# Transposing and scoring the first context inside self-attention's last slots in a decoder layer

## What was changed

The two blocks become one: cross-attention's programs are called at the end of self-attention's on each engine. The 16 tiles of context 0 take banks of self-attention's ring: two tiles in each of the last slice's slots 10 to 15, and four in the tail. The first query tile's four groups of scores stand in the tail too, two ahead of the output projections, one between them and one among the transposes. The splits of the context's natural rows (act_natural, dve_natural), which all stood ahead of the first query tile or beside its scores, now stand in the first query tile's body, two after each group of probabilities, since the rows' buffers lie over self-attention's. Buffers are laid out anew so that ct_h, ct_l, the stage and the first queries lie over what the last slice no longer uses. SyncE loads the context's first pieces in the last slice's slot 7, and the first three query tiles in the slots and the tail.

```diff
+def context_tiles(s, n):
+
+    return (2 * n - 20, 2 * n - 19) if s == NS - 1 and n >= 10 else ()
+
+
...
+            yield from (("ct", tile) for tile in context_tiles(s, n))
+            if n == 7:
+                yield from (("kt", s, 3), ("qt", s, 3))
+            if n == 15 and more:
+                yield from (("kt", s + 1, 1), ("qt", s + 1, 1))
+    yield from (("ct", tile) for tile in range(12, CK))
+    s = NS - 1
+    yield from ((kind, s, t) for kind in "oy" for t in range(ST))
+    yield from (("z", s, m) for m in range(DK))
+
+
...
                 if s == NS - 1:
-                    wait_freed(sp, ("v", s, 1, ST - 1))
-                    cn_v = ctx_n.rearrange("b (t p) d -> b p t d", p=P)
+                    wait_filled(sp, ("qt", s, 3))
                     for n in range(4):
-                        sp.dma_start(stage[:, n], cn_v[0][:, 2 * n:2 * n + 2, :]).then_inc(staged[n], 16)
+                        cross.load_piece(sp, n)
+                    cross.load_q(sp, 0)
...
+            for n in range(8, 10):
+                cross.load_piece(sp, n)
+            cross.load_q(sp, 1)
+            for n in range(10, 12):
+                cross.load_piece(sp, n)
             store(NS - 1)
+            cross.load_q(sp, 2)
             store_q(NS - 1)
             sp.wait_ge(x1_stored, 16 * NS)
             sp.wait_ge(qp_stored, 16 * NS)
+            cross.sync(sp)
 
...
             copy_out(group(s, 3))
+            cross.act_turned(act, 12)
+            cross.act_turned(act, 13)
+            cross.act_query(act, 0)
+            cross.act_turned(act, 14)
+            cross.act_turned(act, 15)
             out_hi(group(s, 3))
+            cross.act_query(act, 1)
             norm2(s, 0)
             norm2(s, 1)
             turned("y", s, 0, x2t_h, y_hi)
+            turned("y", s, 1, x2t_h, y_hi)
             norm2(s, 2)
-            turned("y", s, 1, x2t_h, y_hi)
             norm2(s, 3)
             turned("y", s, 2, x2t_h, y_hi)
             turned("y", s, 3, x2t_h, y_hi)
+            cross.act_exps(act)
             for m in range(DK):
                 query(s, m)
+            cross.act(act)
...
             inverse(group(s, 3), 0)
+            cross.dve_turned(dve, 12)
+            cross.dve_query(dve, 0)
+            cross.dve_turned(dve, 13)
             inverse(group(s, 3), 1)
-            for t in range(3):
+            cross.dve_turned(dve, 14)
+            cross.dve_turned(dve, 15)
+            for t in range(ST):
                 residual(s, t)
                 spread2(s, t)
+                if t == 1:
+                    cross.dve_query(dve, 1)
+                    cross.dve_maxima(dve, 0)
+                    cross.dve_maxima(dve, 1)
             turned("y", s, 0, x2t_h, x2t_l, y_hi)
             constant(s, 0)
-            residual(s, 3)
-            spread2(s, 3)
-            for t in range(1, ST):
+            turned("y", s, 1, x2t_h, x2t_l, y_hi)
+            constant(s, 1)
+            cross.dve_maxima(dve, 2)
+            cross.dve_maxima(dve, 3)
+            cross.dve_shifts(dve)
+            for t in range(2, ST):
                 turned("y", s, t, x2t_h, x2t_l, y_hi)
                 constant(s, t)
+            cross.dve(dve)
...
+            for tile in range(12, CK):
+                cross.pe_turn(pe, tile)
+            cross.pe_scores(pe, 0)
+            cross.pe_scores(pe, 1)
             project_out(s, 0)
             project_out(s, 1)
+            cross.pe_scores(pe, 2)
             project_out(s, 2)
+            project_out(s, 3)
             transposes("y", s, 0)
-            project_out(s, 3)
-            for t in range(1, ST):
-                transposes("y", s, t)
+            transposes("y", s, 1)
+            cross.pe_scores(pe, 3)
+            transposes("y", s, 2)
+            transposes("y", s, 3)
             for m in range(DK):
                 project_query(s, m)
-
-
-def cross_phase(nc, plan, sem, score, work, ident, q_const,
-                ctx_n, wv, bv, x1_dram, qp_dram, x2_dram, staged, ffn):
+            cross.pe(pe)
...
+    def act_turned(act, b, tile):
+        c = slice(P * tile, P * tile + P)
+        if b:
+            act.wait_ge(ct_ready, tile + 1)
+            src = work[:, tile % 2, :]
+        else:
+            ring.wait_filled(act, ("ct", tile))
+            src = ring.bank(("ct", tile))
+        nc.scalar.copy(ct_h[:, :, c], src.rearrange("p (k c) -> p k c", k=DK)).then_inc(ct_hi, 1)
+        if tile % 2 and (b or tile < 8):
+            load_piece(act, nth("ct", b, tile // 2) + 4)
+
+    def act_query(act, g, par):
+        if starts(g):
+            act.wait_ge(pv_done, NS * UN)
+        act.wait_ge(q_landed, g * 16 + 16)
+        nc.scalar.copy(q_h[:, par, :], q_raw[:]).then_inc(q_hi, 1)
+
...
+    def act_program(act):
+        def body(b, t, par, before):
+            g = b * BT + t
+            head = isinstance(t, int) and t == 0
+            end = isinstance(t, int) and t == BT - 1
+            for c in range(4):
+                act.wait_ge(pt_ready, g * 4 + c + 1)
+                nc.scalar.copy(pt_h[:, 4 * c:4 * c + 4, :],
+                               work[:, c % 2, :].rearrange("p (k q) -> p k q", q=P)).then_inc(pth_done, 1)
+                if c == 1 and not head:
+                    act_finish(act, g - 1)
+                if b == 0 and head:
+                    act_natural(act, b, 2 * c)
+                    act_natural(act, b, 2 * c + 1)
+            if not end:
+                act_exps(act, g + 1, 1 - par)
+            if b == 0 and head:
+                act.wait_ge(cb_done, NS)
+                for p in range(NW):
+                    act_natural(act, "wv", p)
+                act.wait_ge(qp_stored, 16 * NS)
...
+    def pe_turn(pe, b, tile):
+        n = nth("ct", b, tile // 2)
+        pe.wait_ge(staged[n % 4], 16 * (n // 4) + 16)
+        if b:
+            out = work[:, tile % 2, :]
+            if tile == 0:
+                pe.wait_ge(ptl_done, (b * BT - 1) * 4)
+            if tile == AHEAD[0]:
+                pe.wait_ge(ptl_done, b * BT * 4)
+            if tile >= 2:
+                pe.wait_ge(ct_lo, tile - 1)
+        else:
+            out = ring.take(pe, ("ct", tile))
+        for k in range(DK):
+            last = PE.transpose(out[:, P * k:P * k + P], stage[:, n % 4, tile % 2, P * k:P * k + P], ident[:])
+        last.then_inc(ct_ready if b else ring.filled, 1)
+
+    def pe_scores(pe, b, g, par, c, head):
+        if c == 0:
+            pe.wait_ge(q_lo, g + 1)
+        if head and b:
+            pe.wait_ge(ct_lo, 4 * c + 4)
+        elif head:
+            ring.wait_freed(pe, ("ct", 4 * c + 3))
+        if starts(g):
+            if c < 2:
+                pe.wait_ge(exp_done, NS * UN)
+            else:
+                pe.wait_ge(o_copied, 2 * NS * HG)
+        else:
+            pe.wait_ge(e_done, (g - 1) * SB + c + 1)
+        for k in range(DK):
+            last = three(PE, score[:, c, :], q_h[:, par, P * k:P * k + P], q_l[:, par, P * k:P * k + P],
+                         ct_h[:, k, 512 * c:512 * c + 512], ct_l[:, k, 512 * c:512 * c + 512],
+                         k == 0, k == DK - 1)
+        last.then_inc(sc_ready, 1)
+
```

More of the change, by code:

```diff
@@ new lines, with __init__, bank, wait_filled @@
+class Ring:
+    def __init__(self, sem, work):
+        self.work, self.order = work, list(ring_uses())
+        self.nth = {key: n for n, key in enumerate(self.order)}
+        self.by_act = [key[0] in ("v", "z") for key in self.order]
+        self.filled, self.act_freed, self.dve_freed = sem("filled"), sem("act_freed"), sem("dve_freed")
+        self.taken = []
+    def bank(self, key):
+        return self.work[:, self.nth[key] % NR, :]
+    def wait_filled(self, eng, key):
+        eng.wait_ge(self.filled, sum(k[0] != "len" for k in self.order[:self.nth[key] + 1]))
+    def wait_freed(self, eng, key):
+        n = self.nth[key]
+        eng.wait_ge(self.act_freed if self.by_act[n] else self.dve_freed,
+                    sum(b == self.by_act[n] for b in self.by_act[:n + 1]))
+    def leave(self, key):
+        assert len(self.taken) == self.nth[key], key
+        self.taken.append(key)
+    def take(self, pe, key):
+        self.leave(key)
+        n = self.nth[key]
+        if n >= NR:
+            self.wait_freed(pe, self.order[n - NR])
+        return self.bank(key)
@@ L353, in attention_phase @@
[L353 to L369, removed]
+    scb, o_bank, r_bank = score[:, 0:2, :], score[:, 2, :], score[:, 3, :]
@@ L690, in _ @@
                             out_hi(group(s, 2))
+                    for tile in context_tiles(s, n):
+                        cross.act_turned(act, tile)
                     if n in (3, 4, 5, 6) and more:
@@ L767, in lengths @@
                 ry = bank(key)[:, 0:NH]
-                wait_freed(dve, ring[nth[key] - NR])
+                wait_freed(dve, ring.order[nth[key] - NR])
                 dve.wait_ge(ss_done, k * ST + ST)
@@ L890, in _ @@
                             constant(s - 1, t)
```

(218 more changed lines are left out.)

712 lines of the change are left out of this document (220 added, 492 removed).

## The program it belongs to

```python
x = x + attn(layernorm(x), qkv_w, qkv_b, out_w, out_b)      # 16 heads of 32, q and k normalised,
                                                            # keys at |j - i| <= 16 and (j - i) even
x = x + xattn(layernorm(x), ctx, ctx, Wq, bq, Wk, bk, Wv, bv)
    # q = query @ Wq + bq; k = key @ Wk + bk; v = value @ Wv + bv
    # softmax(q @ k.T) @ v, one head, 8 * 128 queries against 2048 keys for each sequence
x = x + ffn(layernorm(x), w_gate, w_up, w_down)             # silu(gate) * up, 1536 hidden, int32 weights / 127
```

## Baseline

| | |
|---|---|
| median of 3 runs | 1314.2 us (1312.85 to 1314.47) |
| the profiled execution | 1315.69 us, its span 1314.0 us |
| PE busy | 1238.7 us (94%) |
| VectorE busy | 555.7 us (42%) |
| ScalarE busy | 418.2 us (32%) |
| GpSimd busy | 234.5 us (18%) |
| granted TensorE clock, mean | 0.978 of full speed |

### One profiled run, no edit

How to read it: one execution, slowest core, us unless ns; L and a number is a source line. 1 busy time by engine, 2 the same in 40 slices (tenths; PEclk the granted TensorE clock), 3 DMA queues, 4 the chain that set the end, 5 groups by cost and what they waited for, 6 DMA issues and landing times.

```text
span 1314.0 us, 17223 instructions
## 1 busy us (share of the span) xinstructions
PE 1238.7 (94%) x6888; PEld 997.0 (76%) x6888; DVE 555.7 (42%) x1046; ACT 418.2 (32%) x756; POOL 234.5 (18%) x230
## 2 busy tenths in 40 slices
PE   6899999999975789999999999999999999999999
PEld 4567777777754668888778888887788888888887
DVE  5446675675554263333346233325444223114112
ACT  4245445454341352222334222224332111111111
POOL 0146755654653000000000000000000000000000
PEclk9789999999987999999999999999999999999999
DMA  6100010101121452001143000031330000100000
GB/s 240 64 10 25 9 57 10 64 33 66 60 72 62 148 180 72 25 24 40 43 126 104 24 25 32 32 127 57 105 97 32 32 0 12 52 0 0 33 0 32
DMA packets 47812, 73.31 MB, mean 56 GB/s; under 512 B 4224, under 2 KB 16512, under 8 KB 47744
## 3 DMA queue, kind: packets, MB, share of 16 engines
q1 hardware_dynamic: 44480, 66.08, 15.2%
q10 hardware_dynamic: 3264, 6.29, 1.6%
HBM read 55.58 MB, written 16.78 MB: 55 GB/s over the span
## 4 chain that ended last, share of the span: by engine, by line
PE 57%; issue 4%; DVE 3%; ACT 1%; DMA 1%; POOL 0%; ACTq 0%; DVEq 0%; POOLq 0%
PE score L68 10%; PE score L66 10%; PE score L67 10%; PE work L66 8%; PE work L68 7%; PE work L67 7%; PE work L1500 2%; PE work L1472 1%; DVE cn_l L1350 1%; ACT x_pr L1275 0%; PE work L1509 0%; DMA x_stage<-in_ctx_n 0%; PE score L1822 0%; DVE fxn L1754 0%; DMA x_q_raw<-qp_scratch 0%
## 5 line engine op out<-in xcount | busy, mean ns | idle before, releaser
L66 PE MATMUL score<-fxt_h,w_hl 128*128 128x512 f32 x384 | 149.6, 389 | 0.8 <-DVE fxt_l L1759 0.8
L68 PE MATMUL score<-fxt_h,w_hl 128*128 128x512 f32 x384 | 149.4, 389 | 0.0
L67 PE MATMUL score<-fxt_l,w_hl 128*128 128x512 f32 x384 | 149.4, 389 | 0.0
L1779 DVE SCALAR_TENSOR_TENSOR hid<-score,gate 128x512 f32<-128x512 f32 x48 | 33.2, 692 | 236.6 <-ACT gate L1708 236.6
L1429 DVE TENSOR_TENSOR pt_l<-work,pt_h 128x512 fp32r<-128x512 f32 x64 | 44.0, 691 | 183.0 <-ACT pt_h L1315 182.9
L1708 ACT ACTIVATE gate<-score 128x512 f32<-128x512 f32 x48 | 28.7, 598 | 265.9 <-PE score L68 265.8
L66 PE MATMUL score<-ct_h,x_q_h 128*128 128x512 f32 x256 | 103.6, 405 | 2.6 <-ACT x_pr L1275 2.6
L496 POOL TENSOR_TENSOR probs<-probs,band 128x544 f32<-128x544 f32 (+1 forms) x64 | 89.5, 1398 | 75.2 <-ACT probs L616 75.0
L66 PE MATMUL work<-cn_h,pt_h 128*128 128x512 f32 x256 | 102.8, 402 | 0.0
L68 PE MATMUL score<-ct_h,x_q_l 128*128 128x512 f32 x256 | 100.9, 394 | 0.0
L67 PE MATMUL score<-ct_l,x_q_h 128*128 128x512 f32 x256 | 100.6, 393 | 0.0
(11 more groups left out here) (182 smaller groups left out, 2508.9 us busy)
## 6 DMA issues: line engine op xcount, KB each, us to landing
x_stage<-in_ctx_n SPq DMA_DIRECT2D x16, 512.0 KB, 4.2
x_stage<-in_ctx_n ACTq DMA_DIRECT2D x12, 512.0 KB, 3.6
x_in<-in_x SPq DMA_DIRECT2D x16, 256.0 KB, 2.6
xs<-in_x SPq DMA_DIRECT2D x4, 1024.0 KB, 5.2
x_scratch<-xs SPq DMA_DIRECT2D x4, 1024.0 KB, 4.7
qp_scratch<-xs SPq DMA_DIRECT2D x4, 1024.0 KB, 4.3
x_q_raw<-qp_scratch SPq DMA_DIRECT2D x16, 256.0 KB, 2.7
xr<-x_scratch SPq DMA_DIRECT2D x16, 256.0 KB, 2.6
```

Of the source, the lines that this page charges most:

```text
L66: pe.matmul(out, hi_s, hi_m, start=first, stop=False)
L67: pe.matmul(out, hi_s, lo_m, start=False, stop=False)
L68: return pe.matmul(out, lo_s, hi_m, start=False, stop=last)
L1779: V.scalar_tensor_tensor(hid[:], score[:, 2 * (f % 2) + 1, :], WSCALE, gate[:, f % 2, :], ALU.mult, ALU.mult).then_inc(hid_done, 1)
```

## Forecast, written ahead of the run

TensorE was taken to bound the kernel. 29.7 us removed, with 3.5, 3 and 1 us added back, gave 22 us; 2 us in the first body and 2 us of clock made 26 us: 1288 us, range 1280 to 1298.

## On the chip

Faster: a run takes 1.8% less time than it did.

The changed kernel takes 1290.24 us in the median of 4 runs (1288.89 to 1292.45), beside 1314.34 us for the kernel before (1312.85 to 1315.5): a ratio of 0.9819, 95% interval 0.9802 to 0.9836, 24.1 us less. The span of the profiled execution went from 1314.0 to 1288.6 us.

A forecast was written before the change was run, and what follows sets the result against it.

The forecast's parts named there:

- the 29.7 us at the end of the tail: From the tail's last projection at 438.3 us to the second query tile's score at 468.0 us: all 29.7 us go.
- The gap of 12.0 us: TensorE's wait behind the last slot can hold four tiles and two score groups, 7.4 us; load and bias additions set its end.
- The first output projection 3 to 4 us later: Twelve tiles in the slots cost TensorE 5 us, idle time hides 2; the tail's first output projection comes 3 to 4 us later.
- 1 us for memory traffic: Slower memory traffic adds 1 us before the second query tile's score.
- 3 us net for the other two groups: The other two score groups in the tail cost 5.7 us, partly hidden in waits for normalised rows: 3 us net.
- 2 us in the first query tile's body: In the first query tile's body the 3.38 us wait goes, but eight splits crowd VectorE: 2 us gained.
- 2 us from fewer stretches at the lower clock: Fewer stretches of TensorE at the lower clock give about 2 us on top of the other terms.
- strongest rival: Context tiles stall the slots' chain 2 to 3 us each, value splits starve the first body 10 us: 1319 us; slower 0.02.

## Review

### Why the prediction held, and where its terms were off

**What made the kernel faster.** TensorE bounds this kernel, and between 391 and 481 us it waited for some 29 us (12.0 for the attention output, 5.6 at the border between two program blocks, the rest in waits of up to 3.4 us), where the changed kernel waits for 12 us. The change moved 16 context transposes and the first query tile's four score groups from behind most of these waits into and ahead of them, and took the border between two program blocks away. Measured in steps: with the blocks merged, the context's value splits moved and the buffers placed anew but all of that work still behind self-attention, the kernel took 1304.14 us, against 1314.74 us before; with the context tiles in the slots and the tail, 1300.67 us; with the scores in the tail too, 1290.24 us. So of 24.5 us about 10.4 are the placing of the scores, 10.6 the merged block and what goes with it, and 3.5 the tiles. By the intervals the first two are good to some 3 us, and the intervals of the two kernels that differ by the tiles overlap slightly. The new buffer places alone gave 2.0 us (interval 0.3 to 3.8) of the merged block's part; the rest of it was not timed in parts. As traced, counted from slot 8 of the last slice (the last point at which both kernels have done the same work), TensorE's idle time fell by 18.7 us and its busy time, for the same instructions, by 4.1 us.

**Where it bounds, and the 29.7 us at the end of the tail.** The prediction said that the whole stretch from the tail's last matmul at 438.3 us to the second query tile's score at 468.0 us would go. It did: in the changed kernel this score follows at 443.48 us with no gap behind the tail's last matmul. The stretch held the block change (5.5 to 5.6 us without work in all three traces that have it), and with the blocks merged and nothing else placed early the transposes followed the tail at once.

**The gap of 12.0 us holds four tiles and two groups.** The prediction put these, 7.4 us of work, into the gap, and that held: they took it down to 4.4 us, and with the scores taken out it grew back to 10.9 us. The prediction said that its end is set by the residual rows' load and four bias additions of 4.9 us. That is half right: the low part of the attention output waited only because GpSimd had the bias additions ahead of it in its queue. With the two in the other order the projection started at 401.75 instead of 406.56 us, and the kernel took 1282.0 us.

**The first output projection 3 to 4 us later, and 1 us for memory traffic.** The sum of these two terms, 4.5 us, came out about right, but by luck: the first was too large and the second too small. The first pair of traces has the projection 5.6 us later, counted from slot 8. Over all traces it starts at 43.2 to 45.6 us in the four without early tiles and at 48.4 to 50.0 us in the three with them and the same order on GpSimd, 4.6 us later in the mean. The projection hangs on a chain: the store of the third slice's queries, the load of the last slice's residual rows into the same buffer, the bias additions. The store was issued 1.4 us later in the mean (27.9 to 30.3 us behind slot 8 in four traces without early tiles, 29.8 to 31.3 us in four with them), so the slots gave about that where the prediction had 3 to 4. The load was issued 7.2 to 7.3 instead of 4.3 to 4.4 us behind the store, in all four traces of either kind, and the bias additions began 5.6 to 5.9 instead of 5.2 us behind the load, so the two transfers gave 3.4 us where the prediction had 1. That the context's pieces, which are loaded at the same time, slowed the transfers fits: with the tiles and their later loads put behind the tail, the load was issued 4.3 us behind the store, as before. The transfers alone were not measured.

**3 us net for the other two groups.** The prediction said that the third and fourth group of scores, 5.7 us, would cost 3. Measured 3.3 us: the tail from its first output projection to its first query projection went from 21.0 to 24.3 us with these scores in it (20.2 to 24.2 us in another pair of traces). With the scores taken out of the tail, a 3.25 us wait for normalised rows comes back.

**2 us in the first query tile's body.** The stretch from the second tile's score to the third's went from 29.0 us to 26.5 us, so 2.4 us, but not in the way the prediction had it. The 3.4 us wait for the value splits did go. VectorE was crowded as foreseen, and the debt was paid one step later: the third query tile's split stood behind the split of Wv, and TensorE waited 2.7 us for it and then ran its next score group in 4.23 us. With the two splits in the other order the kernel took 1286.09 us, 4.1 us less.

**2 us from fewer stretches at the lower clock.** As a gain on top of the other terms this did not come. The query projections took 12.6 instead of 13.7 us, but these 1.1 us lie inside the 21.9 us below; the new wait made a new stretch at the lower clock (4.23 instead of 2.85 us for a score group), and behind the first body the changed kernel lost 1.6 us on the old one. The 4.1 us less of busy time are no second gain either: they lie almost wholly in the stretches that the terms above already count. What filled the sum was not in the prediction at all. Slot 8 came 2.6 us earlier, of which 1.2 us lie between 161 and 359 us, where the new buffer places do it: they alone, with nothing else changed, set full-clock matmuls 0.2283 us apart instead of 0.2327 there, and all six kernels with them have the shorter stretch. The rest lies in the opening, where these six, with the same work up to there, are up to 3.5 us apart.

In the first two traces the parts are 21.9 us up to the second tile's score (22 forecast), 2.4 us in the first body (2 forecast), 1.6 us lost behind it (not forecast), and 2.6 us ahead of slot 8 (not forecast). That is 25.3 us, so the forecast of 26 us, for 24.1 us in the medians, owes its closeness partly to luck: two of its terms err in opposite ways, and two that it left out nearly cancel.

**The other side.** The prediction's strongest rival had the ring's banks stall the exponential and mask chain by 2 to 3 us with every context tile, and the value splits starve the first body by 10 us. Neither came. From slot 8 to the last weighted sum the slots took 35.2 instead of 31.7 us with twelve tiles in them (33.7 to 35.2 us in four traces with tiles, 30.7 to 32.9 us in four without).

### What to carry to other kernels

When one engine bounds the kernel, look for the hole in its row and for work behind the hole that needs nothing from it; what each piece gives is bounded by the wait that it covers, and it pays again where the lower clock followed the wait (behind 4.4 us of wait two projections took 2.5 us more). After such a move look at every in-order queue that feeds the bounding engine and ask whether the item it waits for stands behind one that nobody waits for yet: two swaps of this kind, GpSimd's bias additions and VectorE's split of Wv, were worth 8.2 and 4.1 us, a third and a sixth of what the whole rebuilding brought. And a change that moves buffers should be timed with the moved buffers alone, or their effect is put down to the schedule.

### What the runs showed of the hardware

The granted clock could fall after the work had come back, and not in the wait. In the changed kernel the query projections start at full speed behind a 2.1 us wait and slow down 1.0 to 1.3 us later:

```profile
430.88 0.47 PE L168 MATMUL work<-x2t_h,wp_h 128*128 128x512 f32 x1 [2.11 <-DVE x2t_l L795]
...
431.65 0.40 PE L168 MATMUL work<-x2t_h,wp_h 128*128 128x512 f32 x1
431.89 0.46 PE L169 MATMUL work<-x2t_l,wp_h 128*128 128x512 f32 x1
432.14 0.63 PE L170 MATMUL work<-x2t_h,wp_l 128*128 128x512 f32 x1
432.57 0.63 PE L168 MATMUL work<-x2t_h,wp_h 128*128 128x512 f32 x1
...
433.85 0.63 PE L168 MATMUL work<-x2t_h,wp_h 128*128 128x512 f32 x1
```

The granted clock is 1.00 of full speed in the wait and up to 431.89 us, and 0.53 from there to 435.3 us. From 432.57 to 433.85 us three matmuls took 1.28 us, 0.427 us each, at the lower of the two levels, 1.2 GHz; from 430.88 to 431.65 us three took 0.77 us. Ahead of the wait, from 406.56 us on, TensorE had been busy but for gaps of 0.5 and 0.6 us. The Trainium skill's page "TensorE: Matmul & The Clock Gate", section "Wait — 56ns, not 53.3ns?", gives 426.7 ns from start to start for 512 columns at the lower clock, and the trace agrees. For the upper clock it gives 215.7 ns; here it was 227 to 233 ns, and the measurement decides for these float32r matmuls.

The place of the operands in SBUF moved the step between full-clock matmuls by 2%: 0.2327 to 0.2330 us in both traces of the old places, 0.2283 to 0.2290 us in the six traces of the new ones, at 200 to 220 us. At 600 to 620 us, in cross-attention, all eight traces have 0.2274 to 0.2295 us. The Trainium skill's page "SBUF — State Buffer", section "SBUF: two separate sides", says that TensorE never waits for another engine at its SBUF ports. No run here shows whether the 2% come from a port, from the addresses themselves or from the weight loads; that stays open.
